# 8-wide attention of a four-stage transformer on one core: projections, score banks, prologue and the order of the value products rebuilt

**Profile.** The page is one execution under the profiler, slowest core; times in us unless marked ns, Lnnn a source line. Parts: engine busy times, 40 slices in busy tenths (PEclk is TensorE's granted clock), DMA queues, the critical chain, the costliest instruction groups (busy, mean ns, idle before and its releaser), DMA issues. The chain is left out here.

```text
span 1456.1 us, 21387 instructions
## 1 busy us (share of the span) xinstructions
PE 1113.2 (76%) x5946; PEld 725.3 (50%) x5946; DVE 867.5 (60%) x2113; ACT 602.8 (41%) x1448; POOL 557.8 (38%) x567
## 2 busy tenths in 40 slices
PE   3899279999997599664586378999999997455691
PEld 3676234444443567443465255555555554245471
DVE  5443757777774634369634756656656563587445
ACT  1233126666665033221032427756757566220132
POOL 3577411111110277544275513332323321264374
PEclk9999569999999589875588589999999999675696
DMA  5112200000000311350112212222222221310122
GB/s 173 37 54 52 65 15 22 16 14 22 14 14 11 137 51 52 95 203 0 33 48 67 80 46 71 75 64 72 74 57 76 70 64 32 124 81 4 53 53 70
DMA packets 74538, 85.94 MB, mean 59 GB/s; under 512 B 12112, under 2 KB 54864, under 8 KB 74192
## 3 DMA queue, kind: packets, MB, share of 16 engines
q1 hardware_dynamic: 66512, 68.60, 15.8%
q0 software_dynamic: 7936, 16.27, 4.4%
HBM read 42.09 MB, written 13.37 MB: 38 GB/s over the span
## 5 line engine op out<-in xcount | busy, mean ns | idle before, releaser
L1015 DVE TENSOR_REDUCE a_tops<-ps 128x2 fp32r<-128x1024 f32 x128 | 153.4, 1222 | 45.0 <-PE ps L858 43.1
L976 ACT ACTIVATE a_probs<-ps 128x512 f32<-128x512 f32 x256 | 138.9, 595 | 52.9 <-PE ps L866 48.8
L1462 ACT ACTIVATE a_main_turned<-ps 128x384 f32<-128x384 f32 (+1 forms) x192 | 94.1, 525 | 116.1 <-PE ps L1357 66.8
L1451 ACT ACTIVATE a_main_probs<-ps,a_main_neg_top 128x512 f32<-128x512 f32 (+3 forms) x256 | 131.1, 531 | 22.0 <-DVE a_main_neg_top L1507 22.0
L1507 DVE CUSTOM_DVE_ANT_0 ps<-ps,a_main_mask_row 128x512 f32<-128x512 f32 (+3 forms) x256 | 119.3, 517 | 22.6 <-PE ps L1341 21.8
L1341 PE MATMUL ps<-a_main_k,a_main_q 64*128 64x128 f32 (+3 forms) x512 | 97.9, 481 | 37.0 <-ACT a_main_probs L1451 31.3
L866 PE MATMUL ps<-a_q_all,a_k_one 128*128 128x512 f32 x256 | 102.7, 461 | 3.3 <-ACT a_probs L976 2.2
L858 PE MATMUL ps<-a_k_one,a_q_all 128*128 128x512 f32 x256 | 96.7, 462 | 6.5 <-DMA a_k_one<-a_k_all 3.4
L1357 PE MATMUL ps<-ident,a_main_probs 128*128 128x128 f32 x640 | 96.0, 281 | 3.8 <-ACT a_main_turned L1462 2.2
L1357 PEld LDWEIGHTS ps<-ident,a_main_probs 128*128 128x128 f32 x640 | 70.4, 141 | 46.4 <-ACT a_main_turned L1462 35.4
L1289 POOL TENSOR_TENSOR a_main_k<-a_main_k,a_main_swapped 128x512 f32<-128x512 f32 x32 | 40.6, 1268 | 130.5 <-DMA a_main_swapped<-a_main_part 130.5
(11 more groups left out here) (369 smaller groups left out, 2665.8 us busy)
## 6 DMA issues: line engine op xcount, KB each, us to landing
a_main_swapped<-a_main_part SPq DMA_DIRECT2D x256, 64.0 KB, 2.0
r_w<-in_L_W SPq DMA_DIRECT2D x16, 512.0 KB, 8.3
a_main_v_now<-a_v_all SPq DMA_DIRECT2D x32, 256.0 KB, 2.7
r_bias<-in_L_b SPq DMA_DIRECT2D x2, 2560.0 KB, 16.6
f0a_w<-in_L_W SPq DMA_DIRECT2D x8, 512.0 KB, 6.6
a_k_one<-a_k_all SPq DMA_DIRECT2D x64, 64.0 KB, 2.0
f0b_w<-in_L_W SPq DMA_DIRECT2D x8, 512.0 KB, 7.2
f0a_exp_back<-f0a_back SPq DMA_DIRECT2D x8, 256.0 KB, 5.0
```

What stands on the lines that cost most here:

```text
L976: act.activation(probs[:, gi % 2, kc, hh, :], PSC[kc % 2], ACT.Exp, scale=HD8 ** -0.5).then_inc(exped, 1)
L1015: dve.tensor_reduce(tops[:, k % 2, 2 * half:2 * half + 2, ROWS * hh], PTOP[half], AX.X, ALU.max, negate=True).then_inc(top_read, 1)
L1451: last = act.activation(probs[:, k % 2, hh, row:row + keys], PS[bank][:, hh, at:at + keys], ACT.Exp, scale=-1.0, bias=neg_top[:, k % 2, qc ...
L1462: act.activation(turned[:, turned_at(k, hh), row:row + size], PT[(7 * k + n) % 2][:, 0:size], ACT.Copy).then_inc(t_copied, 1)
```

**Old kernel.**

| what | value |
|---|---|
| median of 3 runs (lowest to highest) | 1458.83 us (1457.54 to 1460.3) |
| the profiled execution, its own time | 1457.85 us |
| its span | 1456.1 us |
| mean granted clock of TensorE | 0.864 |
| PE busy over the span | 1113.2 us, 76% |
| DVE busy | 867.5 us, 60% |
| ACT busy | 602.8 us, 41% |
| POOL busy | 557.8 us, 38% |

**Task.**

```python
def _rope(x):
    B = x.shape[0]
    ...
    pos = jnp.arange(B, dtype=jnp.float32)
    ang = pos[:, None] * theta[None, :]
    ...
    neg_half = jnp.concatenate([x[..., :half], -x[..., half:]], axis=-1)
    return x * cos + neg_half * sin
B, S, D = x.shape
q = (x @ Wq.T).reshape(B, S, N_HEADS, HEAD_DIM)
k = (x @ Wk.T).reshape(B, S, N_HEADS, HEAD_DIM)
v = (x @ Wv.T).reshape(B, S, N_HEADS, HEAD_DIM)
q = _rope(q)
k = _rope(k)
...
scores = jnp.einsum('bhqd,bhkd->bhqk', q, k) / np.sqrt(HEAD_DIM)
weights = jax.nn.softmax(scores, axis=-1)
out = jnp.einsum('bhqk,bhkd->bhqd', weights, v)
...
x = x + 0.5 * _L0_ffn_ref(_layernorm(x, axis=-1), L0_ffn_W1, L0_ffn_W2, L0_ffn_Wr)
x = x + _L0_attn_ref(_layernorm(x, axis=-1), L0_attn_Wq, L0_attn_Wk, L0_attn_Wv)
x = x + 0.5 * _L0_ffn_ref(_layernorm(x, axis=-1), L0_ffn_W1, L0_ffn_W2, L0_ffn_Wr)
```

**Change tried.** K and Q are projected once for each batch row, with plain 128 x 128 weights, all eight products ahead of the first group; ScalarE writes the rotated high parts, VectorE (first row) and GpSimd (other rows) the low parts, into `limbs`. SyncE then copies 15 pieces for each group, three parts of Q and three parts of each head's K, into partitions 0 to 95 of `q_all` and `k_one`; partitions 96 to 127 carry the maxima against rows of ones. For the first group the 15 copies are issued from SyncE, ScalarE and GpSimd. The top scores contract over 96 partitions instead of 128. Scores and the turned maxima share a ring of three banks instead of two; the value products and the turned output share the last bank. The tops run one and a half groups ahead. The 16 value products of a group, four for each of four key chunks, stand in one block at the third of the eight steps of the next group (`s == 2`). The maxima are taken over by a copy on ScalarE (`take_rows`) instead of an addition on VectorE. The zeros of `k_one` are written by ScalarE within the norm (`each_scalar`, one quarter ahead of each group's copy) instead of by GpSimd.

```diff
+                if each_scalar is not None:
+                    each_scalar(act, g)
...
-        wq_c, wk_c = st.sb("wq_c", [P, D]), st.sb("wk_c", [P, D])
-        wq_r, wk_r = (st.sb(n, [P, HGROUPS, PER, ROWS]) for n in ("wq_r", "wk_r"))
+        w_qk = st.sb("w_qk", [P, 2, D])
         rope_sb = st.sb("rope", [P, B + 1])
-        rope_now = st.sb("rope_now", [P, 1])
-        consts = st.sb("consts", [P, 3])
-        zero = st.sb("zero", [P, BANK])
-        tq, tk, hq, hk = (st.sb(n, [P, BANK]) for n in ("tq", "tk", "hq", "hk"))
-        k_all = st.sb("k_all", [P, BANK], F32R)
+        rotated = st.sb("rotated", [P, 2, BANK])
+        limbs = st.sb("limbs", [P, B, 2, 2, BANK], F32R)
...
-        PSC = [ps[:, 4 + k, :] for k in range(2)]
-        PO, PM = ps[:, 6, :], ps[:, 7, :]
-        def place_weights(dve):
-            dve.memset(wq_r[:], 0.0).then_inc(placed, 1)
-            dve.memset(wk_r[:], 0.0).then_inc(placed, 1)
+        RING = [ps[:, 4 + k, :] for k in range(3)]
+        PO = ps[:, 7, :]
+        def clear(act, g):
+            act.activation(k_one[:, g, :, :].rearrange("p h n -> p (h n)").rearrange("p (a n) -> p a n", n=P),
+                           ident[:].unsqueeze(1).to_broadcast([P, PER * BANK // P, P]), ACT.Copy, scale=0.0)
+        one_row = limbs[0:1, B - 1, :, :, :]
+        def set_constants(dve):
+            dve.tensor_scalar(one_row.rearrange("p a c (m n) -> p (a c m) n", n=P),
+                              ident[0:1, :].unsqueeze(1).to_broadcast([1, HGROUPS * BANK // P, P]), 0.0, 1.0, ALU.mult, ALU.add)
             dve.memset(tops[:].bitcast(F32), 0.0)
-            dve.wait_ge(placed, 2)
-            for w_c, w_r in ((wq_c, wq_r), (wk_c, wk_r)):
-                for c in range(1, 4):
-                    dve.tensor_copy(w_r[:, :, :, HD8 * c:HD8 * (c + 1)],
-                                    w_c[:].rearrange("p (g h d) -> p g h d", h=PER, d=HD8))
-        def clear(pool):
-            pool.memset(v_one[:], 0.0).then_inc(zeroed, 1)
-            pool.memset(zero[:], 0.0)
-            pool.memset(k_one[:].bitcast(F32), 0.0)
-            pool.wait_ge(zeroed, 1)
-            pool.memset(v_one[:, :, :, HD8:HD8 + 1], 1.0)
-        norm_turn(core, name + "_ln", x, xt, w_v=wv, v=v, on_vector=place_weights, on_pool=clear,
-                  loads=((wq_c[:], wq), (wk_c[:], wk), (rope_sb[:], rope), (consts[:], row_consts)))
+        norm_turn(core, name + "_ln", x, xt, w_v=wv, v=v, on_vector=set_constants,
+                  each_scalar=clear, loads=((w_qk[:, 0, :], wk), (w_qk[:, 1, :], wq), (rope_sb[:], rope)))
...
+        ITEMS = [(b, which) for b in range(B) for which in range(2)]
+        RING_AT = [("score", n) for n in range(10)] + [("rows", 0)] + [("score", n) for n in range(10, EXPS)]
+        score_at = [RING_AT.index(("score", n)) for n in range(EXPS)]
+        rows_at = RING_AT.index(("rows", 0))
+        last_in = {at % 3: at for at in range(len(RING_AT))}
...
+        LIMBS = ((0, 0), (0, 1), (1, 0))
+        ONE_ROWS = LIMB * PARTS
+        def place_q(engine, c, b, gi):
+            engine.dma_start(q_all[LIMB * c:LIMB * (c + 1), gi, :].bitcast(F32),
+                             limbs[LIMB * gi:LIMB * (gi + 1), b, 1, LIMBS[c][1], :].bitcast(F32)).then_inc(spread[gi], 16)
+        def place_k(engine, c, b, gi, hh, placed=None):
+            at, src = LIMB * c + HD8 * hh, HD8 * (PER * gi + hh)
+            engine.dma_start(k_one[at:at + HD8, gi, hh, :].bitcast(F32),
+                             limbs[src:src + HD8, b, 0, LIMBS[c][0], :].bitcast(F32)).then_inc(placed or spread[gi], 16)
         @block.sync
         def _(sp):
-            with sp.Fori(0, B) as b:
+            def distribute(b, gi):
+                for c in range(PARTS):
+                    place_q(sp, c, b, gi)
+                    for hh in range(PER):
+                        place_k(sp, c, b, gi, hh)
+            for hh in range(PER):
+                at = ONE_ROWS + HD8 * hh
+                sp.dma_start(k_one[at:at + 1, :, hh, :].bitcast(F32), one_row.rearrange("p a c n -> p (a c) n").bitcast(F32))\
+                  .then_inc(ones_placed, 16)
+            sp.wait_ge(high_done, 1)
+            for c in range(PARTS):
+                if c == 2:
+                    sp.wait_ge(first_low_done, 1)
+                for hh in range(2):
+                    place_k(sp, c, 0, 0, hh)
+            sp.wait_ge(first_low_done, 2)
+            for gi in range(1, HGROUPS):
+                distribute(0, gi)
+            for b in range(1, B):
+                sp.wait_ge(low_done, 2 * b)
                 for gi in range(HGROUPS):
-                    sp.wait_ge(k_split, HGROUPS * b + gi + 1 + 1)
-                    for hh in range(PER):
-                        r = slice(ROWS * hh, ROWS * (hh + 1))
-                        sp.dma_start(k_one[r, gi, hh, :].bitcast(F32), k_all[r, :].bitcast(F32))\
-                          .then_inc(k_spread[gi], 16)
+                    sp.wait_ge(exped, EXPS * (HGROUPS * (b - 1) + gi + 1))
+                    distribute(b, gi)
+            sp.wait_ge(ones_placed, 16 * PER)
             for gi in range(HGROUPS):
-                sp.wait_ge(k_spread[gi], 16 * PER * B)
+                sp.wait_ge(spread[gi], spread_in(B - 1, gi))
...
-            with pool.Fori(0, NG) as i:
-                pool.wait_ge(roped, 2 * i + 1)
-                pool.wait_ge(k_split, i + 1)
-                pool.tensor_tensor(hk[:].bitcast(F32R), tk[:], zero[:], ALU.add).then_inc(high, 1)
-                pool.wait_ge(roped, 2 * i + 2)
-                pool.wait_ge(q_split, i + 1)
-                pool.tensor_tensor(hq[:].bitcast(F32R), tq[:], zero[:], ALU.add).then_inc(high, 1)
+            pool.memset(v_one[:], 0.0).then_inc(cleared, 1)
+            pool.wait_ge(cleared, 1)
+            pool.memset(v_one[:, :, :, HD8:HD8 + 1], 1.0).then_inc(cleared, 1)
+            pool.wait_ge(high_done, 1)
+            for c in range(PARTS):
+                if c == 2:
+                    pool.wait_ge(first_low_done, 1)
+                place_k(pool, c, 0, 0, PER - 1, by_pool)
+            for j, (b, which) in enumerate(ITEMS[2:]):
+                pool.wait_ge(high_done, 2 + j + 1)
+                pool.tensor_tensor(limbs[:, b, which, 1, :], rotated[:, j % 2, :], limbs[:, b, which, 0, :].bitcast(F32),
+                                   ALU.subtract).then_inc(low_done, 1)
...
-            def project(b, k, w_r, to=PM):
+            def project(j):
+                b, which = ITEMS[j]
+                if 3 <= j < 5:
+                    pe.wait_ge(first_low_done, j - 2)
+                if j >= 5:
+                    pe.wait_ge(high_done, j - 2)
+                pe.matmul(RING[j % 3], w_qk[:, which, :], xt[:, b * BANK:(b + 1) * BANK],
+                          start=True, stop=True).then_inc(projected, 1)
+            def top_scores(b, k, s, at_start=False):
+                half, hh = s % 2, s // 2
                 row, gi = place(b, k)
-                pe.matmul(to, w_r[:, gi, :, :].rearrange("p h r -> p (h r)"), xt[:, bass.ts(row, BANK)],
-                          start=True, stop=True).then_inc(projected, 1)
-            def top_scores(b, k, hh, half):
-                i = HGROUPS * b + k
-                row, gi = place(b, k)
-                if hh == 0 and half == 0:
-                    pe.wait_ge(k_spread[gi], 16 * PER * (row + 1))
-                    pe.wait_ge(q_split, i + 1 + 1)
-                pe.wait_ge(top_read, 2 * PER * i + 2 * hh + half + 1)
+                if s == 0:
+                    pe.wait_ge(spread[gi], spread_in(row, gi))
+                if not (at_start and s < 2):
+                    pe.wait_ge(top_read, 2 * PER * (HGROUPS * b + k) + s - 1)
                 for c in range(2):
                     qc = 2 * half + c
-                    last = pe.matmul(PTOP[half][:, c, :], q_all[:, gi, qc * P:(qc + 1) * P], k_one[:, gi, hh, :],
+                    last = pe.matmul(PTOP[half][:, c, :], q_all[0:LIMB * PARTS, gi, qc * P:(qc + 1) * P],
+                                     k_one[0:LIMB * PARTS, gi, hh, :], start=True, stop=True)
+                last.then_inc(top_filled, 1)
...
+            def rows(b, k, bank):
+                pe.wait_ge(top_read, 2 * PER * (HGROUPS * b + k + 1))
+                for j in range(GROUP):
+                    last = pe.matmul(bank[:, j * P:(j + 1) * P], tops[:, k % 2, j, :], core.ident_r[:],
                                      start=True, stop=True)
-                last.then_inc(top_filled, 1)
-            def scores(m, gi, hh, half):
-                for kc in (2 * half, 2 * half + 1):
-                    pe.wait_ge(exped, 4 * PER * m + 4 * hh + kc + 1)
-                    pe.matmul(PSC[kc % 2], k_one[:, gi, hh, kc * P:(kc + 1) * P], q_all[:, gi, :],
+                last.then_inc(rows_in_psum, 1)
+            def scores(b, k, s, head, tail):
+                gi = k % HGROUPS
+                if s == 0:
```

(292 more changed lines are left out.)

39 lines of the change are left out of this document (15 added, 24 removed).

**Predicted.** The prediction took TensorE's program order as the old kernel's limit; 27 us from 13 full groups and 5 to 6 from the first and last two, less 5 in the prologue: 1458.8 - 33 + 5, about 1431 us, range 1418 to 1446.

**Effect.** Run time went down by 2.3%.

The changed kernel takes 1425.1 us (1422.9 to 1426.6, 4 runs) beside 1458.2 us: a ratio of 0.9771, with a 95% interval of 0.9751 to 0.9792, or 33 us less. The forecast was 1431 us.

A forecast was written before the change was run, and what follows sets the result against it.

The forecast's parts named there:

- TensorE's program order: Steady part of the stage in the kernel before: TensorE's order is the limit, a group takes 16.13 us.
- A group of 14.0 us: Steady groups after the change: an estimated 14.0 us each, 2.1 us less, 27 us over 13 full groups.
- eight reductions: New group: eight steps, each paced by a VectorE top reduction of 1.18 us, 9.4 us in all.
- VectorE's output work: New group: VectorE's work on the output, estimated at 0.9 us.
- 4.2 us block: New group: value products of 4 x 1.06 = 4.2 us, of which VectorE covers about one reduction with buffered tops.
- the wait for the next top: New group: after about one reduction with buffered tops during the value products, VectorE waits for the next; no size given.
- the first and the last two: First group and last two: 5 to 6 us more gain, their order having fewer tops than VectorE could take.
- about 2 us: TensorE's order in each group: the projections taken out, about 2 us, with VectorE's and ScalarE's work for them.
- The prologue: Before the first turned maxima: six more projections, more copies and a norm lengthened by ScalarE's clearing lose 5 us.
- The strongest rival: Copies in each group: 15 at 1.1 us bind it at 16.5 us, ending near 1468 us; chance of slower 0.06.

**Why the prediction was right, and what it left out.**

**What bounds the kernel before: right.** The prediction took TensorE's program order as the limit of a 16.13 us group. With both projections issued twice in each of 14 groups the old kernel took 26.7 us more (24 to 29), and a group 1.72 us more, against 2 x 0.85 x 14 = 24 us of added TensorE work: nothing hid. Whether added VectorE work would have hidden there was not tried.

**The main cause of the measured 33 us** is the group, 16.13 us before and 13.67 after, in two parts that the runs separate. One is the order: with the two projections, three vector operations of 0.74 us, a scalar copy and two GpSimd additions all put back into each full group, and only the new order kept (three score banks, tops one and a half groups ahead so that the maxima are turned in mid-group, one block of value products), the kernel took 1439.7 us, 18.5 us below the old one. The other is the removed work, the remaining 14.5 us: projections leave TensorE, and splits and an addition leave VectorE. These overlap. Put back alone, the projections cost 0.96 us in a group at the full clock (14.63 us), VectorE's work 1.0 us (14.65) and all together 1.24 us (14.91). In the whole time that is 10, 17 and 14.5 us; VectorE's work alone comes out dearest since three of its groups ran at a granted clock of 0.89 or 0.90, which cost about 4 of the 17 us. The 18.5 us hold more than buffers and sequence: the old work's results were waited for by other engines, and nothing waits for the work put back. How much the work's removal alone would give in the old order was not tried.

**A group of 14.0 us: right in its chain, with one term too large.** The prediction let VectorE pace the new group and added eight reductions (9.4 us), VectorE's output work (0.9) and VectorE's idle time behind a 4.2 us block. For the idle time it gave no figure: 14.0 us leaves 3.7, while the block less the one buffered reduction it names is 3.0, so some 0.7 us stands for the wait for the next top, which it names without a size. The trace of after shows the same chain: 2.36 + 2.28 + 4.61 us of reductions, 0.94 us of output work, 3.27 us of idle behind the block and 0.22 us of another wait make 13.68 us. The 3.27 us are the block's 3.56, less 1.08 us in which VectorE still reduced, plus 0.79 us until the next top was ready. The block was over-sized: four chunks in a row take 3.56 us, not four times 1.06, so the group came out 0.33 us shorter than forecast, 4 us over 13 full groups. These groups give 13 x 2.46 = 32 of the 36.4 us that the stage gained behind its prologue, where 27 were forecast; the first and the last two give the other 4.4, where 5 to 6 were forecast. That VectorE alone paces the steps is too simple: two projections put back outside the block lengthened the group by 0.96 us, though they add nothing to VectorE's work. Spread over four steps, with all else as in the changed kernel, the products cost 4.4 us more (1429.5 us). In the trace of before a chunk holds the next product back 0.99 us (from 307.37 to 308.36), four chunks 0.4 us more than the one block. The Trainium skill, "TensorEngine Tiling (Array Packing)", Key Properties, says that changing the tiling mode drains the engine. The trace agrees in that four entries into 32-column products cost 0.4 us more than one; it does not show the drain itself.

**What the gain was put down to: incomplete.** The prediction named the projections' "about 2 us", and the work of VectorE and ScalarE for them, as what the change takes out of the group, and did not price the third bank or the earlier tops. The order carries more. With two score banks in place of three the changed kernel took 1449.8 us, since TensorE's waits for the exponentials rose from 18.9 to 39.6 us over 185 us. And the block, which gains 4.4 us here, made the old kernel 49 us slower when it was the only change (1507.2 us): VectorE restarted late behind it, the seam between groups then waited 2.16 us for the last reduction, and TensorE's granted clock fell to between 0.83 and 0.92 in most groups, which is some 10 of the 49 us. The third bank is one condition for the block: with two banks in the changed kernel the block costs 6 us beside spread products (1449.8 and 1443.6 us) instead of gaining 4.4. That the earlier tops are another is read from the old kernel's seam and was not isolated. The sum came out near because it was made for the whole new group from VectorE's chain, and not as the old group less the removed work; that three banks would let this chain hold was taken for granted, and with two banks most groups take 15.3 us.

**The prologue: right in kind, over-sized.** Forecast was a loss of 5 us. Norm and prologue took 47.6 us after 45.2, a loss of 2.5: 0.6 until the first projection and 1.9 from there to the first turned maxima, where the wait for the copies grew from 3.40 to 6.88 us. ScalarE's four clearings of 1.90 us did slow the norm, but a stall went with GpSimd's memsets, which the prediction had not priced. In the kernel before, one of VectorE's 16 normalising operations took 9126 ns beside three memsets that GpSimd ran one behind the other from 169.96 to 179.08 us; in the kernel after the longest took 346 ns (min/median/max ns, first before, then after; between them two lines of the timeline before):

```profile
L231 DVE TENSOR_SCALAR a_ln_xn<-x_res,a_ln_moments,a_ln_rstd x16: 316/341/9126, 164.3 to 179.4; 128x128 f32<-128x128 f32 x16
```

```profile
170.04 9.70 DVE L231 TENSOR_SCALAR a_ln_xn<-x_res,a_ln_moments,a_ln_rstd 128x128 f32<-128x128 f32 x4 [0.47 <-POOL a_ln_rstd L282]
...
172.16 6.92 POOL L805 MEMSET a_k_one<- 128x8192 f32 x1
```

```profile
L231 DVE TENSOR_SCALAR a_ln_xn<-x_res,a_ln_moments,a_ln_rstd x16: 313/339/346, 166.0 to 172.5; 128x128 f32<-128x128 f32 x16
```

The Trainium skill, "SBUF — State Buffer", in "SBUF: two separate sides", describes an exclusive lock on a port pair that VectorE and GpSimd share, held for a whole instruction; on VectorE's side it holds for instructions in a two-port mode or with two SBUF inputs. The rows, 9126 ns beside the memsets and 346 ns without them, agree with such a lock; no run isolates it, and none shows the mode of the normalising operation.

**The strongest rival, copies that bind the group at 1.1 us each: did not happen.** Five copies take 3.26 us of SyncE's queue (from 300.29 to 303.55), 15 take 9.8 us, under the group's 13.67. Only the first top waited for copies, 6.88 us.

**What stays open.** Undoing parts of the order one at a time costs 25 us (two banks) and 36 us (tops one group ahead, beside the kernel with spread products), more in sum than the whole gain. Half of the 36 us is the clock: groups at a granted clock of 1.00 took 15.5 to 15.7 us, the others 16.8 to 18.9 at 0.82 to 0.90. Even without that the parts make more than 18.5 us, so they depend on each other and cannot be added up. In the time put down to the order, the share of the waits that went with the old work is open too.

**What to carry to other kernels.**

Work out the new group as the longest chain through all engines, with its buffers, rather than as the old group less the removed work: here 10 of 22 us of matmuls cost time in the new kernel, and all of it in the old. A long block of one engine's work is cheap only if every engine behind it has buffered work, and if nothing soon after it must be complete; check where the next full hand-over stands before merging work. When several changes come together, put all the removed work back under the new order in one run: that divides work from order, while undoing order parts singly gives numbers that do not add. And list single groups with their granted clock before reading a difference as waits: an edit that makes TensorE wait can also lower its clock, which here was half of 36 us in one experiment and a quarter of 17 in another.

**What the hardware showed.**

TensorE's clock fell in the midst of a dense stage. Windows of 250 to 400 us, the sums of busy time of each engine, then the granted clock; the kernel after, then tops one group ahead:

```profile
250.00:400.00 150.00, 148.31 (x787) 80.35 (x786) 109.89 (x124) 103.12 (x197) 0.00 (x0) 1.00 0.13 27
```

```profile
250.00:400.00 150.00, 132.77 (x638) 68.81 (x636) 92.73 (x101) 86.48 (x160) 0.00 (x0) 0.91 0.11 24
```

In the second, TensorE waits 1.68 us at the seam at 306.70 us, and the pair of tops that follows takes 1.22 us, against 0.74 for the pair shown in the kernel after. A mean of 0.91 is a mix of the levels 1.2 and 2.4 GHz: so a wait there can cost its own length and then slower products too. Not every such wait does. One seam earlier in the same trace TensorE waited longer and kept its upper level:

```profile
291.07 0.66 PE L934 MATMUL ps<-ident_r,a_tops 128*128 128x128 f32 x4 [2.04 <-DVE a_tops L1080]
291.57 0.67 PE L907 MATMUL ps<-a_k_one,a_q_all 96*128 96x512 f32 x2
```

VectorE's work put back alone gave a granted clock of 0.97 in the stretch from 250 to 400 us (three groups at 0.89 or 0.90, the others at 1.00) and a wide spread of times (1434.8 to 1444.6 us); with the projections added to it the clock was 1.00, and the kernel was no slower.
